# A graph network on one core: four edits to the order and the engines of five stages

## What was changed

Four edits, each in one stage. In the second sums the turning of the rows, the copy out of PSUM, the logits' product, the logits and their stores come one half step later or more, and stand at another place in the order of TensorE and of ScalarE. In attention ScalarE instead of VectorE scales the rows, in four activations behind its squares. In the last nodes the sum of squares comes from the accumulators of four activations instead of one activation and a reduction. In the backward round the scan of ones stands last in VectorE's step instead of behind the scan of the targets' rows.

```diff
@@ -757,7 +757,7 @@
         block = ph.block()
-        halves = of + 7
+        halves = of + 8
 
@@ -783,16 +783,16 @@
                     sp.dma_start(pre[k % 3][:, :, :], slot_rows(g.pre, k)).then_inc(pre_here[k % 3], 16)
-                if (k := edge_at(h, 3)) is not None:
+                if (k := edge_at(h, 5)) is not None:
                     need(sp, logit_done, k - 1)
...
                     sp.dma_start(slot_rows(g.x1, k, g.kept), rows[k % 2][:, :, :]).then_inc(rows_stored[k % 2], 16)
-                if (k := edge_at(h, 5)) is not None:
+                if (k := edge_at(h, 6)) is not None:
                     sp.wait_ge(rowsT_done, k + 1)
                     sp.dma_start(g.x1_dstT[:, slots(k)], rowsT[k % 2][:, :]).then_inc(rowsT_stored[k % 2], 16)
-                if (k := edge_at(h, 6)) is not None:
+                if (k := edge_at(h, 8)) is not None:
                     sp.wait_ge(logit_done, k + 1)
@@ -829,13 +829,6 @@
                     turn_tiles(pe, ps_s, at_src[k % 3], g.ident).then_inc(src_turned, 1)
-                if (k := edge_at(h, 4)) is not None:
-                    pe.wait_ge(rows_done, k + 1)
-                    need(pe, logit_done, k)
-                    turn_tiles(pe, ps_x, rows[k % 2], g.ident).then_inc(rows_turned, 1)
-                if (k := edge_at(h, 5)) is not None:
-                    pe.wait_ge(rowsT_done, k + 1)
-                    pe.matmul(ps_x[:, :], g.att_dst[:, :], rowsT[k % 2][:, :], start=True, stop=True).then_inc(l_summed, 1)
                 if ok(n := h - 1):
@@ -851,6 +844,13 @@
                     pe.matmul(ps_2[:, :], g.w["W2"][:, :], hid1[n % 2][:, :], start=True, stop=True).then_inc(summed2, 1)
+                if (k := edge_at(h, 5)) is not None:
+                    pe.wait_ge(rows_done, k + 1)
+                    need(pe, logit_done, k)
+                    turn_tiles(pe, ps_x, rows[k % 2], g.ident).then_inc(rows_turned, 1)
+                if (k := edge_at(h, 6)) is not None:
+                    pe.wait_ge(rowsT_done, k + 1)
+                    pe.matmul(ps_x[:, :], g.att_dst[:, :], rowsT[k % 2][:, :], start=True, stop=True).then_inc(l_summed, 1)
                 if ok(n := h - 3):
@@ -885,11 +885,6 @@
                     act.activation(hid2[n % 2][:, :], ps_2[:, :], ACT.Relu, bias=g.col[:, 2:3]).then_inc(hid2_done, 1)
-                if (k := edge_at(h, 4)) is not None:
-                    act.wait_ge(rows_turned, k + 1)
-                    need(act, l_summed, k - 1)
-                    reusable(act, rowsT_stored, k)
-                    act.copy(rowsT[k % 2][:, :], ps_x[:, :]).then_inc(rowsT_done, 1)
                 if (k := edge_at(h, 2)) is not None:
@@ -899,13 +894,18 @@
                     dev.sum_squares(act, h, 2, v3[n % 2][:, :, :])
+                if (k := edge_at(h, 5)) is not None:
+                    act.wait_ge(rows_turned, k + 1)
+                    need(act, l_summed, k - 1)
+                    reusable(act, rowsT_stored, k)
+                    act.copy(rowsT[k % 2][:, :], ps_x[:, :]).then_inc(rowsT_done, 1)
 
...
             for h in range(halves):
-                if (k := edge_at(h, 5)) is not None:
+                if (k := edge_at(h, 7)) is not None:
                     landed(dve, goes_here, k)
@@ -1309,7 +1309,7 @@
                     sp.dma_start(eT[k % 2][:, :], g.edge_sums[:, slots(k)]).then_inc(eT_here[k % 2], 16)
-                if (k := at(h, 9)) is not None:
+                if (k := at(h, 10)) is not None:
                     sp.wait_ge(rows_done, k + 1)
@@ -1392,6 +1392,12 @@
                     dev.sum_squares(act, h, 1, v3[k % 2][:, :, :])
+                if (k := at(h, 9)) is not None:
+                    act.wait_ge(ending_done, k + 1)
+                    reusable(act, stored, k)
+                    for j in range(QUAD):
+                        last = act.activation(rows[k % 2][:, j, :], v3[k % 2][:, j, :], ACT.Copy, scale=ending[k % 2][:, j:j + 1])
+                    last.then_inc(rows_done, 1)
 
@@ -1451,9 +1457,6 @@
                     dve.tensor_tensor(ending[k % 2][:, :], dev.scale(h, 1), g.valid_last[:, k * QUAD:(k + 1) * QUAD], ALU.mult).then_inc(ending_done, 1)
-                    reusable(dve, stored, k)
-                    dve.wait_ge(ending_done, k + 1)
-                    dve.tensor_tensor(rows[k % 2][:, :, :], v3[k % 2][:, :, :], per_node(ending[k % 2][:, :]), ALU.mult).then_inc(rows_done, 1)
                 if (k := at(h, 1)) is not None:
...
@@ -1560,8 +1563,10 @@
                     act.wait_ge(value_done, n + 1)
-                    need(act, var_done, n - 2)
-                    act.activation(square[n % 3][:, :, :], value[n % 3][:, :, :], ACT.Square, scale=ROOT).then_inc(squared, 1)
+                    need(act, shifted_done, n - 2)
+                    for j in range(QUAD):
+                        last = act.activation(square[n % 3][:, j, :], value[n % 3][:, j, :], ACT.Square, scale=ROOT, accum_out=var[:, n % 3, j:j + 1])
+                    last.then_inc(squared, 1)
 
@@ -1579,9 +1584,6 @@
                     dve.wait_ge(squared, n + 1)
-                    need(dve, shifted_done, n - 2)
-                    dve.tensor_reduce(var[:, n % 3, :], square[n % 3][:, :, :], mybir.AxisListType.X, ALU.add).then_inc(var_done, 1)
-                    dve.wait_ge(var_done, n + 1)
                     need(dve, rstd_done, n - 2)
@@ -1591,6 +1593,7 @@
                     landed(dve, x_here, n)
+                    need(dve, res_done, n - 2)
                     dve.tensor_tensor(value[n % 3][:, :, :], in_tiles(ps_o[n % 2]), x_in[n % 4][:, :, :], ALU.add).then_inc(value_done, 1)
@@ -1664,6 +1667,8 @@
                     need(sp, totalled, 2 * (n - 3) + 2)
+                    if not last_round:
+                        need(sp, counted, n - 2)
                     gate = slots(q) if last_round else slots_after(q)
@@ -1817,12 +1822,6 @@
                     dve.tensor_tensor_scan(along(dstT[n % 4]), along(keep[n % 3]), along(ps_t[0]), first, ALU.mult, ALU.add).then_inc(dstT_done, 1)
-                    if not last_round:
-                        need(dve, counted, n)
-                        need(dve, cand_in_done, n - 2)
-                        first = end_of(count[(n - 1) % 3]) if n else 0.0
-                        dve.tensor_tensor_scan(along(count[n % 3]), along(keep[n % 3]), g.one[:, 0:1].broadcast_to([P, GROUP]), first,
-                                               ALU.mult, ALU.add).then_inc(counted, 1)
                 if last_round and ok(n := k - 3):
@@ -1872,6 +1871,12 @@
                                              ALU.mult, ALU.add).then_inc(update_in_done, 1)
+                if not last_round and ok(n := k + 1):
+                    need(dve, counted, n)
+                    need(dve, cand_in_done, n - 2)
+                    first = end_of(count[(n - 1) % 3]) if n else 0.0
+                    dve.tensor_tensor_scan(along(count[n % 3]), along(keep[n % 3]), g.one[:, 0:1].broadcast_to([P, GROUP]), first,
+                                           ALU.mult, ALU.add).then_inc(counted, 1)
 
```

More of the change, by code:

```diff
@@ L1482, in last_nodes @@
         (turned, vT_done, r_summed, h_summed, z_summed, reset_done, update_done, cand_h_done, cand_done, diff_done, part_done, newT_done,
-         new_turned, value_done, squared, var_done, shifted_done, rstd_done, res_done) = (ph.sem(n) for n in (
+         new_turned, value_done, squared, shifted_done, rstd_done, res_done) = (ph.sem(n) for n in (
              "turned", "vT_done", "r_summed", "h_summed", "z_summed", "reset_done", "update_done", "cand_h_done", "cand_done", "diff_done",
-             "part_done", "newT_done", "new_turned", "value_done", "squared", "var_done", "shifted_done", "rstd_done", "res_done"))
+             "part_done", "newT_done", "new_turned", "value_done", "squared", "shifted_done", "rstd_done", "res_done"))
         consts = ph.sem("consts")
```

## The computation

```python
def _layernorm(x, axis=-1, eps=1e-05):
    ...
    return (x - m) / jnp.sqrt(v + eps)

# L0: two mean convolutions
h = jax.nn.relu(_sage_conv(x, src, dst, W1l, b1l, W1r, N_NODES))
L0 = _sage_conv(h, src, dst, W2l, b2l, W2r, N_NODES)
# L1: attention over the edges into each node and a loop, 8 heads
logits = jax.nn.leaky_relu(a_src[src] + a_dst[dst], NEG_SLOPE)
alpha = e / denom[dst]
agg = jax.ops.segment_sum(h[src] * alpha[:, :, None], dst, num_segments=n)
# L2: sums of edge features, then a perceptron of three layers and a norm
h = jax.nn.relu(jnp.concatenate([node_feature, agg], axis=-1) @ W1 + b1)
h = jax.nn.relu(h @ W2 + b2) @ W3 + b3
# L3: two rounds of messages and gates
m = jax.nn.relu(x @ mlp_w1[t] + mlp_b1[t]) @ mlp_w2[t] + mlp_b2[t]
a = jax.ops.segment_sum(m, dst, num_segments=n_nodes)
r = jax.nn.sigmoid(gx[:, :h] + gh[:, :h])
z = jax.nn.sigmoid(gx[:, h:2 * h] + gh[:, h:2 * h])
n = jnp.tanh(gx[:, 2 * h:] + r * gh[:, 2 * h:])
hv = (1.0 - z) * n + z * hv
# in the main function, after each layer
x = _layernorm(x + _L0_gnn_ref(...), axis=-1)
```

## Where the time went without the edit

| | |
|---|---|
| median of 3 runs | 4871.87 us (4869.02 to 4874.77) |
| the profiled execution: its time, its span | 4869.6 us, 4867.8 us |
| busy, share of the span | PE 85%, DVE 78%, ACT 50%, POOL 44% |
| mean granted TensorE clock | 0.944 |

### Its profile

How to read it: one execution, slowest core, us unless ns; L and a number is a source line. 1 busy time by engine, 2 the same in 40 slices (tenths; PEclk the granted TensorE clock), 3 DMA queues, 4 the chain that set the end, 5 groups by cost and what they waited for, 6 DMA issues and landing times. The chain is left out here.

```text
span 4867.8 us, 64505 instructions
## 1 busy us (share of the span) xinstructions
PE 4141.6 (85%) x17636; PEld 2513.8 (52%) x17636; DVE 3786.7 (78%) x6230; ACT 2449.2 (50%) x7096; POOL 2133.0 (44%) x1949
## 2 busy tenths in 40 slices
PE   7699999967777769992488878887999997999997
PEld 4477777755555545551255545554444443444443
DVE  4488888866666659996799979998777775777775
ACT  3355555547777766662366666664333332333332
POOL 2477777745444437761000002323333331566664
PEclk9899999989888889996799989998999998999998
DMA  8777777756666646662576644554323232434342
GB/s 275 249 222 225 224 225 224 225 157 188 176 175 175 175 131 203 205 205 67 146 202 193 196 137 159 173 172 147 86 77 85 77 84 61 114 109 120 109 120 59
DMA packets 591040, 772.94 MB, mean 159 GB/s; under 512 B 72945, under 2 KB 305026, under 8 KB 590686
## 3 DMA queue, kind: packets, MB, share of 16 engines
q1 hardware_dynamic: 528014, 640.01, 43.1%
q0 software_dynamic: 59040, 125.44, 9.2%
q10 hardware_dynamic: 3632, 3.37, 0.2%
HBM read 498.59 MB, written 275.47 MB: 159 GB/s over the span
## 5 line engine op out<-in xcount | busy, mean ns | idle before, releaser
L141 POOL DMA_INDIRECT round_at_src<-x,map_src x392 | 435.7, 1111 | 476.1 <-PE round_ps_t L119 364.9
L133 POOL DMA_INDIRECT second_at_src<-h,of_src_s x196 | 228.2, 1164 | 373.0 <-PE second_ps_s L119 299.7
L141 POOL DMA_INDIRECT scores_at_src<-x,map_src x196 | 273.8, 1397 | 154.0 <-PE scores_ps_s L119 63.6
L154 POOL MEMSET nodes_minus_half<- 128x4 f32 x1 | 0.1, 102 | 667.0 <-POOLq L38 667.0
L1514 POOL TENSOR_TENSOR nodes_rstd<-nodes_shifted,nodes_minus_half 128x4 f32<-128x4 f32 x98 | 135.7, 1384 | 331.0 <-DVE nodes_shifted L1586 331.0
L1776 ACT ACTIVATE round_hid<-round_ps_hid,cols_s 128x512 f32<-128x512 f32 x196 | 124.1, 684 | 309.6 <-PE round_ps_hid L1729 309.6
L1845 DVE TENSOR_TENSOR_SCAN round_total<-round_keep,round_total,round_hid 128x512 f32<-128x512 f32 x192 | 236.1, 1270 | 49.2 <-ACT round_hid L1776 49.2
L133 POOL DMA_INDIRECT first_at_dst<-in_x,of_dst_s x196 | 223.0, 1138 | 59.9 <-issue 59.9
L148 POOL DMA_INDIRECT h<-first_rows,of_goal_s x196 | 200.7, 1024 | 81.4 <-issue 58.8
L133 POOL DMA_INDIRECT first_at_src<-in_x,of_src_s x196 | 192.5, 982 | 71.0 <-issue 59.4
L148 POOL DMA_INDIRECT out<-round_res,of_goal_s x196 | 197.6, 1008 | 56.9 <-issue 56.6
(11 more groups left out here) (386 smaller groups left out, 12957.1 us busy)
## 6 DMA issues: line engine op xcount, KB each, us to landing
x<-first_x SPq DMA_DIRECT2D x196, 256.0 KB
h<-hidden_h POOLq DMA_DIRECT2D x98, 260.0 KB, 4.6
hidden_xT<-in_xT SPq DMA_DIRECT2D x98, 256.0 KB, 4.6
first_xT<-in_xT SPq DMA_DIRECT2D x98, 256.0 KB, 2.9
second_x<-x SPq DMA_DIRECT2D x98, 256.0 KB, 3.4
x<-second_x SPq DMA_DIRECT2D x98, 256.0 KB
scores_x_in<-x SPq DMA_DIRECT2D x98, 256.0 KB
x<-scores_x SPq DMA_DIRECT2D x98, 256.0 KB, 2.5
```

The source lines that it names most:

```text
L133: pool.indirect_dma_start(out=rows[:, u, :], out_offset=None, in_=table, in_offset=bass.IndirectOffsetOnAxis(ap=index[:, QUAD * n + u:QUAD ...
L141: pool.indirect_dma_start(out=rows[:, u, :], out_offset=None, in_=table, in_offset=bass.IndirectOffsetOnAxis(ap=column(QUAD * n + u), axis ...
```

## A guess before measuring

Each stage was taken as a pipeline whose repeating step is set by one loop of waits. The terms summed as 4872 - 78 - 29 + 3 = 4768 us, stated as 4770 us, range 4735 to 4812.

## Timing with the edit

Faster: a run takes 1.6% less time than it did.

| kernel | median | runs | ratio to before, 95% interval |
|---|---|---|---|
| before | 4873.32 us | 4 (4869.02 to 4877.59) | |
| changed | 4793.52 us | 4 (4790.0 to 4797.1) | 0.9836 (0.9819 to 0.9853) |

The change, four edits in four stages (the title counts five), makes the kernel faster by 80 us, 1.6%.

The account below looks back on a forecast made before the run.

Parts of the forecast that it names:

- Second sums, -78 us: Second sums: rows turned half a step later, a pair takes 13.6 instead of 15.2 us, 49 times, minus 78 us.
- Backward round, -29 us: Backward round: with the scan of ones last, TensorE's 0.63 us wait goes; minus 0.6 us, 49 times, minus 29 us.
- Attention, +3 us: Attention: VectorE loses 0.7 us of a 10.5 us step, ScalarE gets about 1.05 us; nothing won, plus 3 us.
- That loop: Attention: eviction, squares, rows, copy, deviation, activation and three products, said to take about 10.55 us.
- Last nodes, 0: Last nodes: VectorE loses a 0.68 us reduction, but TensorE and ScalarE close the 4.59 us step; about 0.
- Nothing elsewhere: Stages outside the four edited ones: the forecast's sum has no term for them.
- The way to a slower kernel: Second sums' two new waits eat the gain there, attention stretches 1 us a step (49 us): 4892 us; slower has chance 0.03.

## Afterwards

### Why the prediction held for the whole, and where a term of it was off

The main cause of the measured outcome is TensorE's clock in the second sums: that stage became 68 us shorter, about 58 us of it by the clock (an estimate: 1.54 of every 1.81 us that a quad lost). The backward round won 33 us more; attention lost 23 us and the softmax 8 us. Before, TensorE stood 3.11 us for the rows in every quad, and in nearly every one the granted clock then fell to 0.50, 1.2 GHz, for some 3 us of matmuls; a quad took 15.36 us where the clock fell and 13.82 us where it held, in one and the same kernel. With the rows turned half a step later the gap falls into two of 1.75 and 0.92 us, the clock stays at 1.00, and a quad takes 13.55 us. That most of the gain is the clock and not the order was shown by a kernel with the old order and two products in the gap whose result is thrown away: its quads took 13.83 us at a clock of 1.00, and the kernel 4801.8 us, as good as the edit of the second sums alone (4802.6 us), both 74 us below before (4876.2 us).

The Trainium skill, "TensorE: Matmul & The Clock Gate", section "HAM oscillation — how this bites in real kernels", describes matmul loops whose waits let the clock fall, so that each group behind a wait starts throttled. This case's traces agree for most quads: granted clock 0.50 from 1410 to 1413 us behind the gap, and 1.00 throughout once the gap was filled. They differ in that not every group behind a wait started throttled: five early quads with the same gap kept 1.00, and in attention only every fourth step fell.

The points, one by one, forecast against what the profiled executions show:

- *Second sums, -78 us.* -68 us. The forecast said that the wait for the rows goes, that a wait of about 1.8 us for the logit and one of about 1.1 us for the copy appear, and that a pair takes 13.6 us. The waits are 1.75 and 0.92 us, the pair 13.68 us in the mean. The size was off because a pair lost 1.50 us and not 1.6 us (15.18 us in the mean before), 72 us in 48, and because the lead of 72 us at the last rows had become 68 us at the next stage's first load. That the pair itself came out so near is in part luck, for two misses cancelled: the forecast had 10.3 us of matmuls and 0.4 us lost to the clock, while TensorE was busy for about 10.9 us of a pair (80% of the time) and the clock took nothing. The clock was named in the forecast, but its share was not: it gave 1.54 of the 1.8 us between a late quad of before and a usual one of after.
- *Backward round, -29 us.* -33 us; a usual step went from 14.37 to 13.68 us. The whole idle time before the state's turning went, as forecast, and TensorE, busy 600 of 600 us, bounds the stage now. Two kernels that differ by this edit and that of the last nodes alone took 4802.6 and 4771.1 us.
- *Attention, +3 us.* +23 us. This is the step that failed: "That loop then takes about 10.55 us, so nothing is won". The loop meant is the one in which the product on the hidden rows waits for ScalarE, which had just been given the scaling of the rows. It was the right one, and it takes 10.66 us (the four activations hold up the copy for 1.16 us, not 1.05 us). But the forecast took the mean step of before as the measure and gave no price to the clock, which falls in this stage too. Before, VectorE set the step at 10.48 us and the loop through TensorE had room below it, so a fall of the clock cost 0.7 us in the step behind it (11.18 us); with the room gone it costs 1.69 us, in every fourth step. The numbers close: 10.66 less the 1.16 us of ScalarE's scaling is an estimate of 9.50 us for the old loop, which is 0.98 us of room under 10.48 us, and 1.69 less 0.98 is the 0.7 us of before. With the rows put back on VectorE the kernel took 4771.1 us, with two thrown-away products in TensorE's gap and the rows left on ScalarE 4774.2 us, against 4793.5 us. Against the kernel before, about 8 us of the 23 are the longer usual step, about 11 us the dearer falls and about 4 us the last step of the stage.
- *Last nodes, 0.* -1 us. The step is 4.59 us with and without VectorE's reduction, and TensorE waits 0.49 us for the same copy in both. VectorE's busy share of 98% was read rightly as no bound. That the loop of TensorE and ScalarE (gate product, sigmoid, copy, turning) sets the step fits this but was not tested by a run.
- *Nothing elsewhere.* This is the other term that failed. The softmax, which no edit touches, takes 8 us longer in every kernel with the edit of the second sums. Its first operation waited 39.7 us instead of 32.7 us for the load of the keep flags. That was in no term, and why the load takes longer stays open.
- *The way to a slower kernel*, both new waits in one loop that eats the gain: both waits are there, but they fall into different half steps, and together they are shorter than the old one.

The terms sum to -104 us; measured were -73 us in the two profiled executions and -80 us between the medians. The difference is attention (20 us), the second sums (10 us) and the softmax (8 us), less some 6 us won beyond the forecast in the round, the last nodes and the scores stage.

### What to carry to other kernels

The gaps of 2 to 3 us on TensorE cost more than their length here: look at the granted clock of the matmuls behind a gap, and price the gap with them. Two short gaps can cost far less than one long gap of nearly the same sum; a throwaway product in the gap is a cheap test for which part is the clock's. Before work is moved off a fully busy engine, walk the loop of waits it moves into: here a VectorE at 98% was no bound in one stage, and in another its length was the room in which slow matmuls were hidden.

### What the runs showed that was not expected

The clock does not fall at the same gap each time. In attention a gap of 2.21 us is followed by half clock in every fourth step only. In the second sums of before it held in five early quads of 13.82 us and fell in the later ones, with a gap of 3.11 us in both. In the middle of the changed kernel's second sums the gaps of 1.75 and 0.92 us were never followed by half clock, and the only two longer ones, 2.50 and 2.67 us, both were (below). What decides between a gap that is followed by a fall and one that isn't was not tried.

VectorE's operations can be held up by GpSimd's. The timeline of the changed kernel at the one place where quads took 17.71 and 15.20 us:

```profile
1403.78 2.89 DVE L947 SCALAR_TENSOR_TENSOR second_v<-second_out,second_dev_rstd,second_extra 128x128 f32<-128x128 f32 x4
...
1404.97 1.28 POOL L810 TENSOR_TENSOR second_extra<-second_x,row 128x512 f32<-128x512 f32 x1
...
1406.81 1.58 POOL L810 TENSOR_TENSOR second_extra<-second_x,row 128x512 f32<-128x512 f32 x1 [0.56 <-DVE second_v L947]
1407.19 1.75 DVE L956 TENSOR_TENSOR second_x<-second_v,second_dev_rstd 128x512 f32<-128x512 f32 x1
```

The four operations take 1.14 us elsewhere and 2.89 us here, the scaling 0.68 us elsewhere and 1.75 us here, each time while GpSimd adds; in the usual quads no addition meets these operations. The two quads cost 5.8 us more than two usual ones, and that is not the additions' alone: TensorE's gaps grew to 2.50 and 2.67 us at this place, and the clock fell behind each. The second of them, and the windows of both falls:

```profile
1408.50 1.59 PE L853 MATMUL second_ps_x<-second_rowsT,att_dst_s 128*128 128x512 f32 x2 [2.67 <-ACT second_rowsT L901]
```

```profile
1399.00:1402.00 3.00, 3.00 (x8) 2.35 (x8) 1.10 (x3) 1.28 (x4) 1.53 (x2) 0.50 0.71 215
1409.00:1412.00 3.00, 3.00 (x7) 2.00 (x6) 0.54 (x1) 2.63 (x12) 0.00 (x0) 0.51 0.87 284
```

It can also go the other way. Near the end of the stage it is the addition that takes longer, 1.89 instead of 1.28 us, and VectorE's scaling keeps its 0.68 us:

```profile
1679.61 1.89 POOL L810 TENSOR_TENSOR second_extra<-second_x,row 128x512 f32<-128x512 f32 x1 [4.97 <-DVE second_v L947]
1679.69 0.68 DVE L956 TENSOR_TENSOR second_x<-second_v,second_dev_rstd 128x512 f32<-128x512 f32 x1
```

The Trainium skill, "SBUF — State Buffer", section "SBUF: two separate sides", says that a VectorE operation with two inputs in SBUF and a GpSimd operation that reads SBUF exclude each other for a whole instruction. The trace agrees with it, in both directions; no run here took the additions away.
